# A last layer norm of 512 columns moved into the end of the state space stage and done in two halves of 256 columns

## The chip, the cores and the metric

The kernel runs on all 8 cores of one Trainium2 chip, the same program on each with its own inputs. The metric is the device time in microseconds of the slowest core. Each core has TensorE (PE, with its weight loads, PEld), VectorE (DVE), ScalarE (ACT), GpSimd (POOL) and SyncE (SP), which issues the DMAs here. Each engine works through its own instructions in order; semaphores are the only order between engines.

## The reference

The input is an image batch of 4 x 128 channels x 32 x 32. Six layers follow one another, most with a normalisation ahead and a residual around: a local attention in 5 x 5 windows, a non-local block with pooled keys, a causal attention with 8 heads over 1024 tokens, a mixture of 8 experts, a state space layer, and a second mixture of 8 experts. The case is about the end of the fifth layer, the norm, and the start of the sixth, here in a shortened form:

```python
y = jnp.moveaxis(ys, 0, 1) + Dp[None, None, :, None] * xs
y = _rmsnorm(y * jax.nn.silu(z), gnorm_w, 1e-05)
t = x + jnp.einsum('ble,de->bld', y, W_out)          # end of the state space layer
xf = (t - mean(t)) / jnp.sqrt(var(t) + 1e-05)        # over the 128 channels of a token
gate_logits = xf @ Wg + bg                           # two experts a token
out = sum over e of w_dense[:, e] * (gelu(xf @ W1[e] + b1[e]) @ W2[e] + b2[e])
```

W1[e] is 128 x 512 and W2[e] 512 x 128. Products that need more precision than one pass gives are made of a high part (rounded to the matmul's format) and a low part (the rest): three matmuls instead of one (`in_parts`, lines 307 to 311, printed as L309, L310 and L311). The subtraction that makes a low part is the helper `low` (L305), so all low parts carry that line.

## The kernel before

Two cores share an image. Each computes all 1024 tokens (columns) up to the state space stage, channels in partitions, and from there the output of its own 512 columns, `XO[:, HALF:N]`, in four chunks of 128 columns.

The stages follow each other in every engine's program: stages 1 to 3, norms, `experts1`, `norm(2)`, `stage5` (the state space layer), `norm(3)` and `experts2`. `end_stage` is a barrier: the engine drains, adds one to `stage_end`, and waits until all four engines have done so.

**The tail of `stage5`.** For each chunk j: TensorE makes the output of the scan (`outputs`, L1151 to L1158), DVE multiplies it by the gate (`gated`, L1679), ACT squares it, TensorE sums the squares and multiplies by the output weights (`tail`, L1171 and L1173), ACT takes the root and copies the product (`tail`, L2105 and L2106), DVE takes the reciprocal (`inverse`, L1684), TensorE spreads it over the partitions (`spread`, L1180), DVE multiplies and adds to XO (`added`, L1690 and L1691). Between these, DVE has pairs of low parts of the last mixture's weights by hand (`low_weights2`): those numbered 12 to 15 (experts 6 and 7, both weight matrices) stand between `added(0)` and `gated(3)`, and between `added(1)` and `inverse(3)`.

**`norm(3)`** works on all 512 columns at once: TensorE subtracts the mean by a matmul with `centre` (L792), ACT squares (L1903) while DVE copies the deviations (L1411), TensorE takes the variance (L797), ACT the root (L1914), DVE the reciprocal (L1434), TensorE spreads it (L803), DVE multiplies (L1439), TensorE makes the router's logits (L822), ACT the high part `xh` (L1928) and DVE the low part `xl` (L305). Between them TensorE has two groups of 3 matmuls that fill its time (`idle`, L722), and ACT loads its table for Exp through a dummy activation (L1925).

**`experts2`** makes 32 parts of h (8 experts x 4, index j), 512 columns each: `up(j)` on TensorE, gelu twice on ACT (L2049 and L2051), the low part of h on DVE (`low_h(j)`), and `down(j)` on TensorE four steps behind. TensorE makes six `up` ahead of the first `down`, while DVE works out the router (L1521 to L1540) from the logits. ACT makes part j only after `low_h(j - 4)`, and expert e's weights need their low parts (`wl_out`) ahead of its first `up` and `down`. POOL adds the experts' outputs to XO, DVE the last one (L1603), and SP then writes the output.

Of the kernel before, what the change touches and what calls it, by code (L numbers as in the profile page):

```python
# [5 lines left out]
ALU = mybir.AluOpType  # L6
# [86 lines left out]
def build(nc, A, out):  # L93
    ctx = ExitStack()
    with ctx:
# [469 lines left out]
        def _(pe):  # L565
# [408 lines left out]
            def experts2(m, k):  # L974
# [42 lines left out]
                end_stage(pe, k)  # L1017

            def stage5(k):
                wait_loaded(pe, MAMBA)  # L1020
# [197 lines left out]
                tail(3)  # L1218
                spread(2)
                spread(3)  # L1220
                end_stage(pe, k)

# [6 lines left out]
            norm(2, None, XO, BOTH, rms=True)  # L1229
            stage5(4)  # L1230
            norm(3, None, XO, OWN, moe=moe2)
            experts2(moe2, 5)

        @block.vector
        def _(dve):
# [343 lines left out]
            def experts2(m, k):  # L1579
                router(m, MOE2)  # L1580
                fc = m.chunks

                def low_h(j):
                    dve.wait_ge(g_out, m.j0 + j + 1)
                    low(dve, m.hl[:, j % 8, :], m.h[:, j % 4, :], m.hh[:, j % 8, :]).then_inc(h_out, 1)

                def weigh(e):
                    dve.wait_ge(dn_mm, m.u0 + e + 1)
                    dve.wait_ge(cb_out, e + 1)
                    wait(dve, xa_done, e - 1)  # L1590
                    dve.scalar_tensor_tensor(m.yw[:, e % 2, :], ps[:, 4 + e % 2, :], m.b2[:, e:e + 1], m.cb[:, e % 2, :],
                                             ALU.add, ALU.mult).then_inc(yw_out, 1)

                for j in range(m.steps):
                    low_h(j)
                    if j % fc == 0 and j // fc >= WEIGH_LAG:
                        weigh(j // fc - WEIGH_LAG)
                for e in range(E - WEIGH_LAG, E):
                    weigh(e)
                dve.wait_ge(yw_out, E)  # L1600
                dve.wait_ge(xa_done, E - 1)
                x = XO[:, m.cols[0]]
                dve.tensor_tensor(x, x, m.yw[:, (E - 1) % 2, :], ALU.add).then_inc(xa_done, 1)  # L1603
                end_stage(dve, k)
# [11 lines left out]
            def low_weights2(first, last):  # L1616

                m = moe2
                for n in range(first, last):
                    e, j = divmod(n, 2)  # L1620
                    l, w, h = ((m.w1l, m.w1, m.w1h), (m.w2l, m.w2, m.w2h))[j]
                    dve.wait_ge(wh_out, m.w0 + n + 1)
                    low(dve, l[:, e, :], w[:, e, :], h[:, e, :]).then_inc(wl_out, 1)

            def stage5(k):
# [60 lines left out]
                def added(j):  # L1686
# [3 lines left out]
                    link(dve.tensor_tensor(osb[:, x], osb[:, x], ps[:, TAIL_BANK[j], P:2 * P], ALU.mult))  # L1690
                    dve.tensor_tensor(x_own, x_own, osb[:, x], ALU.add)  # L1691

# [38 lines left out]
                added(0)  # L1731
                low_weights2(12, 14)
                gated(3)
                inverse(2)
                added(1)
                low_weights2(14, 2 * E)
                inverse(3)
                added(2)
                added(3)
                end_stage(dve, k)  # L1740

# [6 lines left out]
            norm(2, None, XO, BOTH, xr, rms=True)  # L1748
            stage5(4)
            norm(3, None, XO, OWN, XN, moe=moe2)  # L1750
            experts2(moe2, 5)

        @block.scalar
        def _(act):
# [285 lines left out]
            def experts2(m, k):  # L2040
# [24 lines left out]
                end_stage(act, k)  # L2065

            def stage5(k):
                v = {n: t[:].rearrange("p c h -> p (c h)") for n, t in small.items()}
# [68 lines left out]
                for j in range(OWN0):  # L2137
                    tail(j)
                    if j + 2 < OWN0:
                        square(j + 2)  # L2140
                end_stage(act, k)

# [6 lines left out]
            norm(2, None, XO, BOTH, rms=True)  # L2149
            stage5(4)  # L2150
            norm(3, None, XO, OWN, moe=moe2)
            experts2(moe2, 5)

        @block.gpsimd
        def _(pool):
# [101 lines left out]
            def stage5(k):  # L2257
# [36 lines left out]
                weigh_c(3)  # L2294
                end_stage(pool, k)

# [8 lines left out]
            experts1(moe1, 3)  # L2305
            stage5(4)
            experts2(moe2, 5)

# [85 lines left out]
```

## Time and profile before

| | us |
|---|---|
| median of 3 runs | 589.03 |
| the three runs | 586.56, 589.03, 654.57 |
| the profiled execution, its own time | 587.76 |
| its span on the slowest core, core 6 | 586.0 |
| spans of the other cores | 581.7 to 584.5 |
| granted TensorE clock, mean of each core | 0.979 to 0.991 |

The span goes from the first to the last instruction of a core; the execution's own time is 1.8 us longer than that of its slowest core. "Granted clock" is the share of TensorE's full 2.4 GHz that the chip gave it. In a timeline a line merges neighbouring instructions of one kind: start, time from the first start to the last end, line of the kernel, what is written and read, number of instructions; in brackets is the idle time of the engine ahead of it and what ended it. A float32 matmul is two instructions. The last fifth of the run is the state space stage (about 470 to 525.5 us on core 6), the norm, and the experts from 532.4 us to the end.

### The profile page before, as it was taken

What the parts mean: (1) busy time and instruction counts of PE and PEld (TensorE: products, weight loads), DVE (VectorE), ACT (ScalarE), POOL (GpSimd) and SP (SyncE); (2) the same over time, 40 slices, a digit from 0 to 9 for tenths busy, and PEclk for the clock granted to TensorE, in tenths of its full rate; (3) what the DMA queues carried; (4) which work ended last, traced back from release to release, by engine and by line L of the source; (5) the groups of instructions that cost most, each with busy time, mean ns of one, the idle gap of its engine ahead of it and who ended that gap; (6) DMA issues with size and microseconds to landing.
All of it is one profiled execution on the core that took longest, in us unless ns stands there. A gap on an engine that the chain in (4) does not pass through costs nothing.

```text
span 586.0 us, 11550 instructions; the slowest of 8 cores (581.7 to 586.0 us)
## 1 busy us (share of the span) xinstructions
PE 531.1 (91%) x4320; PEld 416.0 (71%) x4350; DVE 397.3 (68%) x762; ACT 380.0 (65%) x823; POOL 196.0 (33%) x249
## 2 busy tenths in 40 slices
PE   3878999999998887899999999999999799887997
PEld 2667888888864543667788888888666388455885
DVE  3667798898964354576778766766367877756665
ACT  4357788778775565577767566656566575537996
POOL 3333555465631341032233322223442004500223
PEclk9879999999999899999999999999999999999999
DMA  8600000000000000000000000020290000000000
GB/s 211 204 1 2 2 3 2 2 2 2 2 7 9 6 1 0 1 2 1 1 2 2 1 0 1 1 74 1 66 316 3 0 2 1 1 1 1 1 1 18
DMA packets 7546, 14.02 MB, mean 24 GB/s; under 512 B 3948, under 2 KB 5700, under 8 KB 7108
## 3 DMA queue, kind: packets, MB, share of 16 engines
q1 hardware_dynamic: 7492, 13.29, 7.3%
q8 instruction: 35, 0.57, 0.4%
q14 instruction: 19, 0.16, 0.1%
HBM read 12.76 MB, written 0.26 MB: 22 GB/s over the span
## 4 chain that ended last, share of the span: by engine, by line
PE 64%; issue 10%; POOL 9%; ACT 7%; DVE 6%; DMA 1%; SPq 1%; PEld 1%; PEldq 1%; DVEq 0%; ACTq 0%; POOLq 0%
PE ps L309 11%; PE ps L310 10%; PE ps L311 10%; PE ps L873 6%; PE ps L676 3%; POOL qm L2168 3%; POOL prob L2176 3%; PE ps L642 3%; PE ps L754 3%; PE ps L663 2%; PE ps L653 2%; DMA wmaskf<-in_wmask 1%; PE ps L792 1%; PE ps L797 1%; PE ps L578 1%
## 5 line engine op out<-in xcount | busy, mean ns | idle before, releaser
L2230 POOL TENSOR_SCALAR prob<-prob,rsum 128x128 f32<-128x128 f32 (+3 forms) x64 | 47.8, 748 | 135.9 <-DVE rsum L1475 135.9
L305 DVE TENSOR_TENSOR pTl<-ps,pTh 128x512 fp32r<-128x512 f32 (+2 forms) x96 | 50.4, 552 | 48.1 <-ACT pTh L1988 48.0
L1815 ACT ACTIVATE od<-ps 32x256 f32<-32x256 f32 x128 | 48.0, 375 | 33.8 <-PE ps L676 32.7
L1988 ACT ACTIVATE pTh<-ps 128x512 fp32r<-128x512 f32 (+2 forms) x96 | 43.6, 489 | 26.1 <-PE ps L873 24.7
L2176 POOL TENSOR_TENSOR prob<-prob,sum 128x512 f32<-128x512 f32 x32 | 34.4, 1075 | 72.4 <-DVE sum L1311 72.4
L1979 ACT ACTIVATE prob<-ps,nmax 128x128 f32<-128x128 f32 (+3 forms) x64 | 47.6, 744 | 8.4 <-DVE nmax L1468 8.0
L305 DVE TENSOR_TENSOR moe_hl<-moe_h,moe_hh 128x512 fp32r<-128x512 f32 x48 | 35.6, 742 | 19.0 <-ACT moe_hh L2051 16.7
L1468 DVE TENSOR_REDUCE nmax<-ps 128x1 f32<-128x128 f32 (+3 forms) x64 | 48.0, 749 | 0.2 <-PE ps L863 0.2
L873 PE MATMUL ps<-ident,prob 128*128 128x128 f32 x288 | 43.1, 277 | 0.9 <-POOL prob L2230 0.8
L642 PE MATMUL ps<-k,qm 64*64 64x64 f32 x1024 | 37.8, 225 | 4.6 <-issue 0.4
L642 PEld LDWEIGHTS ps<-k,qm 64*64 64x64 f32 x1024 | 33.4, 138 | 11.5 <-issue 11.5
L873 PEld LDWEIGHTS ps<-ident,prob 128*128 128x128 f32 x288 | 33.2, 141 | 10.2 <-POOL prob L2230 6.5
L309 PE MATMUL ps<-pTl,vh 128*128 128x512 f32 (+1 forms) x96 | 37.5, 391 | 1.1 <-DVE pTl L305 1.1
L2168 POOL TENSOR_TENSOR qm<-q,hmask 128x512 f32<-128x512 f32 x32 | 33.9, 1061 | 13.2 <-ACT q L1790 9.3
L676 PE MATMUL ps<-probT,vw 64*128 64x128 f32 x512 | 38.1, 289 | 0.1
L309 PE MATMUL ps<-xl,qh 128*128 128x512 f32 (+2 forms) x96 | 37.5, 391 | 0.0
L676 PEld LDWEIGHTS ps<-probT,vw 64*128 64x128 f32 x512 | 32.1, 191 | 4.8 <-issue 2.3
L663 PE MATMUL ps<-w,xband 128*128 128x128 f32 x256 | 35.2, 282 | 0.0
L1302 DVE TENSOR_REDUCE max<-ps 128x8 f32<-128x512 f32 x32 | 21.9, 686 | 19.0 <-PE ps L642 18.5
L310 PE MATMUL ps<-xh,ql 128*128 128x512 f32 (+2 forms) x96 | 33.3, 347 | 0.0
L311 PE MATMUL ps<-pTh,vh 128*128 128x512 f32 (+1 forms) x96 | 33.3, 346 | 0.0
L311 PE MATMUL ps<-xh,qh 128*128 128x512 f32 (+2 forms) x96 | 33.2, 346 | 0.0
(334 smaller groups left out, 1433.0 us busy)
## 6 DMA issues: line engine op xcount, KB each, us to landing
moe_w<-in_moe_w SPq DMA_DIRECT2D x2, 2048.0 KB, 11.6
X<-in_x SPq DMA_DIRECT2D x4, 512.0 KB, 8.7
wqkvT<-in_wqkv SPq DMA_DIRECT2D x1, 1536.0 KB, 10.5
moe_w<-in_moe_w SPq DMA_DIRECT2D x2, 512.0 KB
wmaskf<-in_wmask SPq DMA_DIRECT2D x1, 768.0 KB, 7.5
cwb<-in_cwb SPq DMA_DIRECT2D x1, 640.0 KB, 5.2
self<-in_sel SPq DMA_DIRECT2D x1, 512.0 KB, 6.7
wproj<-in_wproj SPq DMA_DIRECT2D x1, 512.0 KB, 9.6
```

The lines of the kernel that those rows point to most:

```text
L305: return eng.tensor_tensor(dst, whole, high.bitcast(F32), ALU.subtract)
L309: pe.matmul(dst, wh, xl, start=start, stop=False)
L310: pe.matmul(dst, wl, xh, start=False, stop=False)
L311: return pe.matmul(dst, wh, xh, start=False, stop=stop)
L642: mm = pe.matmul(ps[half, n % 2, s * KB:(s + 1) * KB].rearrange("p (x y) -> p x y", y=WIN), qm[half, n % 2, j, :, :].rearrange("p h q -> p ...
L676: mm = pe.matmul(ps[:, 4 + u, m * P:(m + 1) * P], vw[keys, n % 2, m, :], probT[keys, n % 2, m, :], start=True, stop=True)
L873: mm = pe.transpose(ps[:, 4 + bank, m * P:(m + 1) * P], prob_keys(s, first + m, 1), ident[:])
L1468: dve.tensor_reduce(nmax2[:, s % 8:s % 8 + 1], banks.rearrange("p b k -> p (b k)")[:, 0:(t + 1) * P], AX.X, ALU.max, negate=True).then_inc ...
L1815: ins = act.activation(od[r, n % 2, :, :, :].rearrange("p h s q -> p s h q"), own, ACT.Copy)
L2168: pool.tensor_tensor(qm[:, n % 2, :, :, :], q.unsqueeze(2).broadcast_to([P, NB, H0 // 2, QB]), hmask[:].unsqueeze(1).unsqueeze(3).broadcas ...
L2176: pool.tensor_tensor(pr, pr, sum0[:, n % 2, :].unsqueeze(2).broadcast_to([P, NB, KB]), ALU.mult)\
L2230: pool.tensor_scalar(pr, pr, rsum2[:, s % 4:s % 4 + 1], 1.0, ALU.mult, ALU.mult).then_inc(nm_done, 1)
```

## The change

`norm(3)` is gone as a stage, and so is the barrier ahead of it. Its work stands at the end of `stage5`, in two halves (h = 0 and 1) of 256 columns, each with its own semaphore steps and its own PSUM banks (0 and 4 for the first, 3 and 6 for the second):

- TensorE: `own_mean(0)` stands between the spreads of chunks 2 and 3 and waits for the sum of chunk 1; `own_variance(0)`, `own_mean(1)`, `own_spread(0)`, `own_variance(1)`, `own_logits(0)`, `own_spread(1)` and `own_logits(1)` follow the spread of chunk 3. The filler matmuls are left out.
- DVE: `added` now signals each chunk's sum (`xo_done`). Behind the last of them stand deviations 0, reciprocal 0, the memset, deviations 1, product 0, reciprocal 1, product 1, and the low part of all 512 columns.
- ACT: square 0, root 0, square 1, root 1, the dummy Exp with its table load, and the high part of all 512 columns.
- The low parts of weights 12 to 15 leave the tail of `stage5` on DVE. In `experts2` two of them follow `low_h(1)` and two `low_h(3)`.
- POOL's barrier at the end of `stage5` is left out too. The last stage's barrier number becomes 4.

In each engine's list of stages `stage5(4)`, `norm(3, ...)` and `experts2(moe2, 5)` become `stage5(None)` and `experts2(moe2, 4)`. The rest of the diff:

```diff
--- before.py
+++ after.py
@@ -1016,6 +1016,37 @@
                     down(j)
                 end_stage(pe, k)
 
+            def own_mean(h, bank):
+
+                pe.wait_ge(xo_done, 2 + 2 * (h + 1))
+                x = slice(HALF + h * 2 * P, HALF + (h + 1) * 2 * P)
+                pe.matmul(ps[:, bank, 0:2 * P], centre[:], XO[:, x], start=True, stop=True).then_inc(mean_mm, 1)
+
+            def own_variance(h, bank):
+
+                pe.wait_ge(sq_done, NORM_TILES[3] + h + 1)
+                for m in range(2):
+                    mm = pe.matmul(ps[:, bank, m:m + 1], sq[:, h, m * P:(m + 1) * P], avg[:, 0:1], start=True, stop=True)
+                mm.then_inc(var_mm, 1)
+
+            def own_spread(h, bank):
+
+                pe.wait_ge(rstd_ready, NORM_TILES[3] + h + 1)
+                for m in range(2):
+                    mm = pe.matmul(ps[:, bank, m * P:(m + 1) * P], rstd[:, h, m:m + 1].broadcast_to([P, P]), ident[:],
+                                   start=True, stop=True)
+                mm.then_inc(rb_mm, 1)
+
+            def own_logits(h):
+
+                pe.wait_ge(xn_done, NORM_OUT[3] + h + 1)
+                for m in range(2):
+                    at = 2 * h + m
+                    mm = pe.matmul(ps[:, 7, at * E:(at + 1) * E], XN[:, HALF + at * P:HALF + (at + 1) * P], moe2.wg[:],
+                                   start=True, stop=True)
+                if h == 1:
+                    mm.then_inc(lg_mm, 1)
+
             def stage5(k):
                 wait_loaded(pe, MAMBA)
 
...
@@ -1217,8 +1248,16 @@
                 spread(1)
                 tail(3)
                 spread(2)
+                own_mean(0, 0)
                 spread(3)
-                end_stage(pe, k)
+                own_variance(0, 4)
+                own_mean(1, 3)
+                own_spread(0, 4)
+                own_variance(1, 6)
+                wait_loaded(pe, MOE2)
+                own_logits(0)
+                own_spread(1, 6)
+                own_logits(1)
 
             stage1()
             stage2(0)
...
@@ -1593,6 +1631,8 @@
 
                 for j in range(m.steps):
                     low_h(j)
+                    if j in (1, 3):
+                        low_weights2(11 + j, 13 + j)
                     if j % fc == 0 and j // fc >= WEIGH_LAG:
                         weigh(j // fc - WEIGH_LAG)
                 for e in range(E - WEIGH_LAG, E):
...
@@ -1621,6 +1661,22 @@
                     l, w, h = ((m.w1l, m.w1, m.w1h), (m.w2l, m.w2, m.w2h))[j]
                     dve.wait_ge(wh_out, m.w0 + n + 1)
                     low(dve, l[:, e, :], w[:, e, :], h[:, e, :]).then_inc(wl_out, 1)
+
+            def own_deviations(h, bank):
+
+                dve.wait_ge(sq_done, NORM_TILES[3] + h + 1)
+                dve.tensor_copy(dev[:, h, 0:2 * P], ps[:, bank, 0:2 * P])
+
+            def own_inverse(h):
+
+                dve.wait_ge(std_done, NORM_TILES[3] + h + 1)
+                dve.reciprocal(rstd[:, h, 0:2], nstd[:, h, 0:2]).then_inc(rstd_ready, 1)
+
+            def own_normed(h, bank):
+
+                dve.wait_ge(rb_mm, NORM_BACK[3] + h + 1)
+                x = slice(HALF + h * 2 * P, HALF + (h + 1) * 2 * P)
+                dve.tensor_tensor(XN[:, x], dev[:, h, 0:2 * P], ps[:, bank, 0:2 * P], ALU.mult).then_inc(xn_done, 1)
 
             def stage5(k):
                 v = {n: t[:].rearrange("p c h -> p (c h)") for n, t in small.items()}
...
@@ -1688,7 +1744,7 @@
                     x = slice(j * P, (j + 1) * P)
                     x_own = XO[:, HALF + j * P:HALF + (j + 1) * P]
                     link(dve.tensor_tensor(osb[:, x], osb[:, x], ps[:, TAIL_BANK[j], P:2 * P], ALU.mult))
-                    dve.tensor_tensor(x_own, x_own, osb[:, x], ALU.add)
+                    dve.tensor_tensor(x_own, x_own, osb[:, x], ALU.add).then_inc(xo_done, 1)
 
                 dve.wait_ge(a_ready, 1)
                 steps(0)
...
@@ -1729,15 +1785,21 @@
                 gated(2)
                 inverse(1)
                 added(0)
-                low_weights2(12, 14)
                 gated(3)
                 inverse(2)
                 added(1)
-                low_weights2(14, 2 * E)
                 inverse(3)
                 added(2)
                 added(3)
-                end_stage(dve, k)
+                own_deviations(0, 0)
+                own_inverse(0)
+                dve.memset(moe2.rows[:, :, PARTS * E:], 0.0)
+                own_deviations(1, 3)
+                own_normed(0, 4)
+                own_inverse(1)
+                own_normed(1, 6)
+                dve.wait_ge(xh_done, NORM_OUT[3] + 1)
+                low(dve, xl[:, HALF:N], XN[:, HALF:N], xh[:, HALF:N]).then_inc(xl_done, 1)
 
             stage1()
             stage2(0)
...
@@ -2064,6 +2125,16 @@
                 copy_spread(E - 1)
                 end_stage(act, k)
 
+            def own_square(h, bank):
+
+                act.wait_ge(mean_mm, NORM_TILES[3] + h + 1)
+                act.activation(sq[:, h, 0:2 * P], ps[:, bank, 0:2 * P], ACT.Square).then_inc(sq_done, 1)
+
+            def own_root(h, bank):
+
+                act.wait_ge(var_mm, NORM_TILES[3] + h + 1)
+                act.activation(nstd[:, h, 0:2], ps[:, bank, 0:2], ACT.Sqrt, bias=eps5[:]).then_inc(std_done, 1)
+
             def stage5(k):
                 v = {n: t[:].rearrange("p c h -> p (c h)") for n, t in small.items()}
                 act.wait_ge(nm_ready, 1)
...
@@ -2138,7 +2209,13 @@
                     tail(j)
                     if j + 2 < OWN0:
                         square(j + 2)
-                end_stage(act, k)
+                own_square(0, 0)
+                own_root(0, 4)
+                own_square(1, 3)
+                own_root(1, 6)
+                act.activation(warm[:, 1:2], eps5[:], ACT.Exp)
+                act.wait_ge(xn_done, NORM_OUT[3] + 2)
+                act.activation(xh[:, HALF:N], XN[:, HALF:N], ACT.Copy).then_inc(xh_done, 1)
 
             stage1()
             stage2(0)
...
@@ -2292,7 +2368,6 @@
                     weigh_state(i)
                 weigh_c(2)
                 weigh_c(3)
-                end_stage(pool, k)
 
             pool.memset(avg[:], 1.0 / C)
             pool.memset(ones[:], 1.0)
```

## Rows read from the trace of the kernel before

**Rows 1.** page, part 1: busy us (share of the span) xinstructions
```profile
PE 531.1 (91%) x4320; PEld 416.0 (71%) x4350; DVE 397.3 (68%) x762; ACT 380.0 (65%) x823; POOL 196.0 (33%) x249
```

**Rows 2.** chain of waits, core 6, end of state space stage: start, us, what
```profile
523.03 0.60 DVE moe_w1l L305
...
524.36 0.50 PE ps L1180 x2
...
525.21 0.29 DVE XO L1691
525.58 1.14 PE ps L792 x2
```

**Rows 3.** timeline, core 6, TensorE: start, us, instructions [idle before <-releaser]
```profile
522.82 0.39 PE L1180 MATMUL ps<-ident,yrs 128*128 128x128 f32 x2
...
527.46 1.05 PE L797 MATMUL ps<-avg,sq 128*128 128x1 f32 x8
...
529.07 1.16 PE L803 MATMUL ps<-ident,rstd 128*128 128x128 f32 x8
...
532.40 0.50 PE L309 MATMUL ps<-xl,moe_w1h 128*128 128x512 f32 x1 [0.33 <-DVE xl L305]
...
542.16 0.39 PE L309 MATMUL ps<-moe_hl,moe_w2h 128*128 128x512 f32 x1
```

**Rows 4.** windows, core 6: stretch, its us, busy (xinstructions) by engine, PEclk, DMA, GB/s
```profile
534.00:540.00 6.00, 3.84 (x18) 2.30 (x17) 4.30 (x13) 5.99 (x11) 0.00 (x0) 1.00 0.00 0
540.00:550.00 10.00, 10.00 (x44) 8.11 (x44) 5.38 (x8) 9.20 (x16) 1.69 (x1) 1.00 0.00 1
```

**Rows 5.** timeline, core 6, DVE
```profile
520.83 0.42 DVE L1679 TENSOR_TENSOR dev<-ps,sz 128x256 f32<-128x256 f32 x1
...
524.15 0.15 DVE L1684 RECIPROCAL yrs<-gstd 128x1 f32<-128x1 f32 x1
...
528.84 0.18 DVE L1434 RECIPROCAL rstd<-nstd 128x4 f32<-128x4 f32 x1 [0.65 <-ACT nstd L1914]
...
530.27 0.69 DVE L1439 TENSOR_TENSOR XN<-dev,ps 128x512 f32<-128x512 f32 x1 [1.03 <-PE ps L803]
...
538.08 0.69 DVE L305 TENSOR_TENSOR moe_hl<-moe_h,moe_hh 128x512 fp32r<-128x512 f32 x1 [0.46 <-ACT moe_hh L2051]
...
540.89 0.69 DVE L305 TENSOR_TENSOR moe_hl<-moe_h,moe_hh 128x512 fp32r<-128x512 f32 x1 [0.95 <-ACT moe_hh L2051]
...
582.84 0.69 DVE L1603 TENSOR_TENSOR XO<-XO,moe_yw 128x512 f32<-128x512 f32 x1
```

**Rows 6.** timeline, core 6, ACT
```profile
523.18 0.27 ACT L2106 ACTIVATE XN<-ps 128x128 f32<-128x128 f32 x1
526.80 0.60 ACT L1903 ACTIVATE sq<-ps 128x512 f32<-128x512 f32 x1 [3.36 <-PE ps L792]
528.54 0.26 ACT L1914 ACTIVATE nstd<-ps,eps 128x4 f32<-128x4 f32 x1 [1.14 <-PE ps L797]
528.83 1.28 ACT L1925 ACT_TABLE_LOAD   x1
530.12 0.20 ACT L1925 ACTIVATE warm<-eps 128x1 f32<-128x1 f32 x1
530.99 0.63 ACT L1928 ACTIVATE xh<-XN 128x512 fp32r<-128x512 f32 x1 [0.67 <-DVE XN L1439]
```

**Rows 7.** windows, core 7 (first row) and core 5 (second)
```profile
523.00:526.00 3.00, 3.00 (x13) 2.36 (x14) 0.40 (x2) 1.75 (x3) 0.00 (x0) 0.50 0.00 0
...
531.00:533.00 2.00, 2.00 (x6) 1.54 (x6) 1.79 (x9) 1.99 (x5) 0.00 (x0) 0.50 0.00 0
```

**Rows 8.** timeline, core 7 (TensorE), then core 5 (TensorE, DVE)
```profile
525.04 1.91 PE L803 MATMUL ps<-ident,rstd 128*128 128x128 f32 x8
...
529.10 0.50 PE L309 MATMUL ps<-xl,moe_w1h 128*128 128x512 f32 x1 [0.33 <-DVE xl L305]
...
579.58 0.69 DVE L1603 TENSOR_TENSOR XO<-XO,moe_yw 128x512 f32<-128x512 f32 x1
```

More of the change, by code:

```diff
@@ L1229, in _ @@
             norm(2, None, XO, BOTH, rms=True)
-            stage5(4)
-            norm(3, None, XO, OWN, moe=moe2)
-            experts2(moe2, 5)
+            stage5(None)
+            experts2(moe2, 4)
         @block.vector
@@ L1748, in _ @@
             norm(2, None, XO, BOTH, xr, rms=True)
-            stage5(4)
-            norm(3, None, XO, OWN, XN, moe=moe2)
-            experts2(moe2, 5)
+            stage5(None)
+            experts2(moe2, 4)
         @block.scalar
@@ L2149, in _ @@
             norm(2, None, XO, BOTH, rms=True)
-            stage5(4)
-            norm(3, None, XO, OWN, moe=moe2)
-            experts2(moe2, 5)
+            stage5(None)
+            experts2(moe2, 4)
         @block.gpsimd
@@ L2305, in _ @@
             experts1(moe1, 3)
-            stage5(4)
-            experts2(moe2, 5)
+            stage5(None)
+            experts2(moe2, 4)
 def kernel(**inputs):
```

## Prediction

> **What bounds the kernel now.** I read the page first: TensorE is busy for 91% of the span and the others for 33 to 68% [rows 1], so time has to be looked for where TensorE waits. Then I read the chain of waits of core 6, the core that sets the time, from 500 us on, the timelines of DVE, ACT and PE over 519 to 543 us, and windows for the share and the clock of TensorE. All times below are on core 6's clock before the change.
>
> Four parts follow one another. Up to 525.50 the tail of the state space stage turns out its last two columns of chunks. The chain there runs through DVE: after the sum of chunk 1 DVE makes two low parts of expert weights, and only then the reciprocal that TensorE spreads for chunk 3, after which chunk 3 is multiplied and added [rows 2]. From 525.58, right behind that last sum, comes the norm: mean, square, variance, root, reciprocal, spread, product, high part, low part, each waiting for the one before; the first expert matmul starts at 532.40 [rows 3]. From 534 to 540 ACT is the bound, busy 5.99 of 6.00 us; from 540 on TensorE is, busy 10.00 of 10.00 [rows 4]. So whatever makes xl ready sooner moves the start of gelu, and the end with it. The end follows the first expert matmul by a fixed distance: 582.84 + 0.69 − 532.40 = 51.13 us [rows 3, 5].
>
> **The barrier is worth nearly nothing.** The last sum ends at 525.21 + 0.29 = 525.50 and the mean starts at 525.58 [rows 2]. A wait on that sum alone would leave about the same 0.08. What the change can gain is (a) the low parts out of DVE's queue and (b) a norm whose last link is 256 columns wide, with the first half beside it.
>
> **(a) The low parts leave the tail.** Of the four moved (about 0.60 us each from start to start), the first two end as chunk 3's product with the gate is released and delay nothing; I count 0. The last two fill DVE from 523.03 to the reciprocal at 524.15 [rows 2, 5]. Without them the reciprocal waits for ACT, whose copy ends at 523.18 + 0.27 = 523.45 [rows 6], and starts at 523.48. It gains 0.67 and not 1.2: ACT is late next. The spread that follows needs TensorE free: the one before it started at 522.82 [rows 3], then the first half's mean is put in between. That needs the sum of chunk 1 (523.03), starts at 523.11 and occupies TensorE for 0.43, so it is out of the way at 523.54; the spread starts at 523.48 + 0.21 = 523.69, as before (524.15 to 524.36) [rows 2, 5]. Chunk 3 is then added at 525.50 − 0.67 = 524.83.
>
> **(b) The norm by halves.** None of the 256-column pieces is in the trace except one on DVE: 0.42 for a product from PSUM against 0.69 at 512 columns [rows 5]. The others I take between the nearest forms. Mean: 0.50 for two instructions of 128 columns (the spread of chunk 3) and 1.14 for two of 512 [rows 2]; so each 128 columns add 0.21 to a fixed 0.29, 256 columns take 0.71, and they occupy TensorE for some 0.43 of it. Square: 0.27 at 128 and 0.60 at 512, so 0.40 [rows 6]. Variance, four instructions instead of eight: 1.05 becomes 0.60. Spread, likewise: 1.16 becomes 0.71 [rows 3]. Root 0.26 and reciprocal 0.18 stay [rows 5, 6]. A hand-over between engines is 0.03 to 0.09, as between the rows.
>
> First half: mean 523.11 to 523.81, square 523.90 to 524.30, variance from 524.36 (behind the spread) to 524.96, root to 525.25. DVE reads the deviations only behind the last sum, 524.77 to 525.19, then the reciprocal 525.28 to 525.46. It is thus nearly done when the second starts.
> Second half: mean 524.91 to 525.61; square 525.70 to 526.10; the first half's spread stands ahead of the variance in TensorE's queue (525.52, occupied until 525.96) and is out in time; variance 526.16 to 526.76; root 526.79 to 527.05; reciprocal 527.08 to 527.26. Here a wait is added: the first half's logits stand ahead of this spread and wait for the first half's product, which DVE does behind the second deviations, 526.48 to 526.90. The logits go at 526.98 and occupy TensorE 0.4, so the spread starts at 527.38 instead of 527.32 and ends at 528.09. Product 528.12 to 528.54. Before, it ended at 530.27 + 0.69 = 530.96 [rows 5]. **Gain: 2.4 us**, 0.67 from (a) and 1.75 from the halves: second mean to second product is 3.63 us instead of 5.38.
>
> The high part, the low part, the router and the two table loads behind it are unchanged in form and 512 wide, so all shifts by 2.4. One cover just holds: ACT's table load for Exp sits between the root and the high part. Before it ran 528.83 to 530.11, its first use ended at 530.32 and the high part started at 530.99 [rows 6]. After, root end 527.05 + 1.28 + 0.20 = 528.55, exactly when the product ends. A faster norm could bring no more than this.
>
> In sentences of its own: the Trainium skill, ScalarE: Activation LUTs, "What ACT_TABLE_LOAD costs", gives a switch 1283 ns plus a drain of about 1380 ns, 2.66 us in all. By that rule, as an estimate, the high part would wait until about 529.9 and the sum would be a gain of 1.0. The trace does not agree on this path: the use starts 0.01 after the load ends [rows 6].
>
> **The low parts inside the experts.** DVE makes two behind the low part of h number 1 and two behind number 3. Number 2 ran 538.08 to 538.77 and becomes 538.74 to 539.43; number 4 ran 540.89 to 541.58 and becomes about 541.13 to 541.82 [rows 5]. Queued behind them are only these. Number 2 is read by TensorE first at 542.16 [rows 3], 2.7 us after it is there; number 4 is read some 3 us after. The weights themselves belong to experts 6 and 7, some 25 us later. Cost 0; with the cover gone it would be up to 4 × 0.60 = 2.4 us, the whole gain.
>
> **SP and POOL.** No DMA is moved. SP's queue waits only for the last expert sum, and POOL has no work between the two stages (x0 in [rows 4]); its barrier cost nothing and its removal brings nothing.
>
> **Sum.** Span 586.0 − 2.4 = 583.6; the execution's own time is 587.76, so 585.3 by this, called 585.4. The three runs (586.56, 589.03, 654.57) have their median 1.27 above the profiled one; the profiled one lies between the two lower ones, so I keep to it. All forms at their lower ends gain 3.1 and at their upper ends 0.9: 584.7 to 586.9.
>
> **Rivals.**
> *TensorE at 1.2 GHz in the norm.* The filler matmuls of the norm are gone. Core 7 shows such a norm: a granted clock of 0.50, the level of 1.2 GHz, over 523 to 526, and the spread 1.91 instead of 1.16 [rows 7, 8], behind a tail in which TensorE waited for the reciprocal. It had its fillers, so they do not prevent it. In the second half it costs 0.38 for the spread, 0.34 for the variance by the same ratio, 0.43 for the mean and up to 0.3 for the logits ahead: the gain falls to 0.9 to 1.3, time 586.5 to 586.9. If it falls only in the expert stage it costs nothing: core 5 ran at 0.50 over 531 to 533, yet needed 579.58 − 529.10 = 50.48 from first expert matmul to the start of the last sum, core 6 50.44 [rows 3, 5, 7, 8], since ACT is the bound there. The Trainium skill, TensorE: Matmul & The Clock Gate, "What's actually happening", calls the lower clock the default that activity lifts; by that rule fewer fillers make this rival likelier in more cores.
> *Slower than before.* The low clock of the norm lasts on past the ACT-bound start into the stretch from 540, where every matmul counts. The price is one more us per us of work (at 2.4 GHz) issued there, on top of 1.3. It decides from 1.1 us of such work on; 3 us of it give 585.4 + 1.3 + 3 = 589.7. Against it: cores 5 and 6 show full clock by then.
> *The low parts are not hidden* behind ACT's bound: up to 587.8, no change. Against it are the 2.7 us of slack.
> *The table load holds ACT longer than its row.* If its first use had to wait once more as long as the load itself, 1.28 us, the high part would start at 529.83, the gain would be 1.15 and the time 586.6. Against it: the use starts 0.01 us after the load [rows 6]. It is the rule of the Trainium skill, ScalarE: Activation LUTs, named above.
>
> **Numbers.** Forecast 0.66; clock in the norm 0.20; slower 0.05; low parts uncovered 0.04; table load 0.02; a gain above 3.1 through an order I misjudge 0.03. The time is that of the first. The range takes in the bounds, the clock case and the 1.2 us by which the undisturbed runs lie either side of the profiled one: 582.9 to 588.2. Two per cent, about what a measurement of this kernel can tell from no change, is 11.8 us; every case lies within it but for something outside this account: faster 0.01, same 0.97, slower 0.02.
>
> **What would show it.** Right: last reciprocal of the tail about 0.7 earlier and started by ACT; 3.6 us from second mean to second product; the high part starting as the Exp load's first use ends; no wait of TensorE or ACT for low parts of h numbers 2 and 4; 51.1 us from first expert matmul to the end. Wrong: a norm as long as before (clock, or the logits holding up the spread), a longer distance from first expert matmul to the end, or the tail's chain not moving because ACT ends later than 523.45.

## Result and profile after

The changed kernel's median is 583.6 us (582.47 to 587.51, 20 runs), against 586.91 us, the median of 20 runs of the kernel before. Two of those 20 took 654 us, because the chip has a second, slower state that comes and goes whatever the kernel; the ratio goes by the other runs. It is 0.9959, 95% interval 0.9943 to 0.9974: 2.4 us less, within 2% as forecast. A second set gave 0.9962 (0.9940 to 0.9984). The medians lie further apart, 3.3 us, and the means without the two runs, 586.58 and 584.08, lie 2.5 apart; the ratio is the figure to go by. The forecast was a gain of 2.4 us, 585.4 us in a range of 582.9 to 588.2. The time is 1.8 us lower than 585.4: 0.85 of that is the level it was worked from (587.76 for one execution, where 20 runs have a median of 586.91), and the rest comes of the medians being 3.3 and not 2.4 apart.

The page of the profiled execution, its span and part 1, which answers to [rows 1]:

```profile
span 582.8 us, 11540 instructions; the slowest of 8 cores (578.5 to 582.8 us)
...
PE 534.4 (92%) x4316; PEld 421.3 (72%) x4346; DVE 397.8 (68%) x765; ACT 379.7 (65%) x825; POOL 195.7 (34%) x249
```

The slowest core is core 0 this time. DVE's timeline there (start, us, instructions, idle time ahead), which answers to [rows 5]:

```profile
519.12 0.42 DVE L1735 TENSOR_TENSOR dev<-ps,sz 128x256 f32<-128x256 f32 x1 [1.17 <-PE ps L1189]
...
521.77 0.16 DVE L1740 RECIPROCAL yrs<-gstd 128x1 f32<-128x1 f32 x1 [0.45 <-ACT XN L2177]
...
522.83 0.29 DVE L1747 TENSOR_TENSOR XO<-XO,XN 128x128 f32<-128x128 f32 x1
523.04 0.42 DVE L1668 COPY dev<-ps 128x256 f32<-128x256 f32 x1
...
527.32 0.42 DVE L1679 TENSOR_TENSOR XN<-dev,ps 128x256 f32<-128x256 f32 x1 [1.86 <-PE ps L1036]
...
535.52 1.28 DVE L305 TENSOR_TENSOR moe_hl<-moe_h,moe_hh 128x512 fp32r<-128x512 f32 x2
...
537.93 0.68 DVE L305 TENSOR_TENSOR moe_hl<-moe_h,moe_hh 128x512 fp32r<-128x512 f32 x1
```

The last reciprocal of the tail starts 521.77 − 519.12 = 2.65 us after chunk 3's product with the gate, released by ACT, as forecast; before it was 524.15 − 520.83 = 3.32 [rows 5]. The low parts of h numbers 2 and 3 follow the first pair of moved low parts (535.52, two merged), number 4 the second pair.

TensorE's timeline of the same core, which answers to [rows 3]:

```profile
521.37 0.70 PE L1023 MATMUL ps<-XO,centre 128*128 128x256 f32 x2
521.99 0.49 PE L1211 MATMUL ps<-ident,yrs 128*128 128x128 f32 x2
522.54 0.61 PE L1029 MATMUL ps<-avg,sq 128*128 128x1 f32 x4
523.18 0.70 PE L1023 MATMUL ps<-XO,centre 128*128 128x256 f32 x2
...
524.35 0.61 PE L1029 MATMUL ps<-avg,sq 128*128 128x1 f32 x4
525.23 0.99 PE L1045 MATMUL ps<-moe_wg,XN 128*128 128x8 f32 x4 [0.27 <-DVE XN L1679]
526.08 1.20 PE L1036 MATMUL ps<-ident,rstd 128*128 128x128 f32 x4
...
529.18 0.80 PE L309 MATMUL ps<-xl,moe_w1h 128*128 128x512 f32 x1 [0.36 <-DVE xl L305]
```

The first half's mean stands between two spreads and is out of the way. Both means take 0.70 and both variances 0.61, as interpolated. But the first logits take 0.99 and the second spread 1.20; in core 1 below, at the full clock, they take 0.58 and 0.69. Windows over the core show why (stretch, its us, busy by engine PE, PEld, DVE, ACT, POOL, then the granted clock, DMA share and GB/s):

```profile
522.00:524.50 2.50, 2.40 (x15) 1.77 (x14) 1.88 (x8) 1.03 (x3) 0.00 (x0) 1.00 0.00 0
524.50:528.00 3.50, 2.71 (x13) 2.36 (x14) 1.17 (x4) 1.97 (x4) 0.00 (x0) 0.60 0.00 0
528.00:531.50 3.50, 3.14 (x10) 2.58 (x11) 2.82 (x10) 2.16 (x4) 0.00 (x0) 0.50 0.02 5
531.50:540.00 8.50, 7.12 (x33) 5.54 (x32) 7.20 (x16) 8.15 (x15) 0.00 (x0) 0.97 0.00 0
```

TensorE's granted clock falls from 1.00 to 0.50 (1.2 GHz) between the second variance and the first logits, where TensorE waits for DVE, and is back at full before 534. In core 1 the norm ran at the full clock. There, DVE's product of chunk 3 with the gate and its second product of the norm:

```profile
516.82 0.42 DVE L1735 TENSOR_TENSOR dev<-ps,sz 128x256 f32<-128x256 f32 x1 [1.17 <-PE ps L1189]
...
524.10 0.42 DVE L1679 TENSOR_TENSOR XN<-dev,ps 128x256 f32<-128x256 f32 x1 [0.94 <-PE ps L1036]
```

TensorE:

```profile
520.88 0.70 PE L1023 MATMUL ps<-XO,centre 128*128 128x256 f32 x2
...
522.93 0.58 PE L1045 MATMUL ps<-moe_wg,XN 128*128 128x8 f32 x4 [0.27 <-DVE XN L1679]
523.37 0.69 PE L1036 MATMUL ps<-ident,rstd 128*128 128x128 f32 x4
...
525.96 0.55 PE L309 MATMUL ps<-xl,moe_w1h 128*128 128x512 f32 x1 [0.78 <-DVE xl L305]
```

and ACT, which answers to [rows 6]:

```profile
522.98 1.28 ACT L2216 ACT_TABLE_LOAD   x1
524.27 0.20 ACT L2216 ACTIVATE warm<-eps 128x1 f32<-128x1 f32 x1
524.55 0.63 ACT L2218 ACTIVATE xh<-XN 128x512 fp32r<-128x512 f32 x1
```

Here the chain is as worked out: from the second mean (520.88) to the end of the second product (524.52) 3.64 us, forecast 3.63; the Exp load's first use ends at 524.47, the high part starts at 524.55. The cover just holds.

One measure serves all that follows: **D**, from the start of DVE's product of chunk 3 with the gate (519.12 above) to the first expert matmul (529.18 above), 10.06 us here. The second measure is **T**, from the first expert matmul to the end of the last sum. Over the eight cores of each profile:

| kernel | D at full clock | D, mean of 8 | cores at 1.2 GHz in the norm | T |
|---|---|---|---|---|
| before | 11.57 | 12.21 | 3 | 51.13 |
| before, second profile | 11.56 | 12.17 | 2 | 51.13 |
| changed | 9.14 | 9.73 | 6 | 51.13 |
| changed, second profile | 9.14 | 9.66 | 7 | 51.13 |

A core whose TensorE falls to 1.2 GHz in the norm is called a low-clock core below, and "at full clock" is said of the norm alone. In the three other cores of the changed kernel the clock fell too, just behind the norm: core 1's granted clock was 0.50 for some 3 us from its first expert matmuls on, and T stayed 51.12. T is 51.12 to 51.17 in all 32 cores. So the whole change lies in D: 12.19 less 9.70 is 2.5 us, about the 2.4 us of the ratio. The spans say the same: averaged over all cores and the runs that the second ratio uses they are 582.24 us before and 579.94 after, 2.3 less.

### The profile page after: what moved, and what is told of

Read it like the earlier page. It is cut to its first block, busy times and chain, and to the rows that moved or that the text cites. A ratio compares the mean times of both kernels' runs of the same rounds, so it can differ in the third digit from the quotient of the medians.

```text
span 582.8 us, 11540 instructions; the slowest of 8 cores (578.5 to 582.8 us)
## 1 busy us (share of the span) xinstructions
PE 534.4 (92%) x4316; PEld 421.3 (72%) x4346; DVE 397.8 (68%) x765; ACT 379.7 (65%) x825; POOL 195.7 (34%) x249
## 4 chain that ended last, share of the span: by engine, by line
PE 64%; issue 10%; POOL 9%; ACT 8%; DVE 6%; DMA 1%; SPq 1%; PEld 1%; PEldq 1%; DVEq 0%; ACTq 0%; POOLq 0%
PE ps L309 11%; PE ps L310 10%; PE ps L311 10%; PE ps L873 6%; PE ps L676 3%; POOL qm L2244 3%; POOL prob L2252 3%; PE ps L642 3%; PE ps L663 2%; PE ps L754 2%; PE ps L653 2%; DMA wmaskf<-in_wmask 1%; ACT prob L1926 1%; PE ps L578 1%; PE ps L792 1%
```

## Experiments

**Low parts moved alone.** The norm and the barrier as before.

```diff
                 added(0)
-                low_weights2(12, 14)
                 gated(3)
                 inverse(2)
                 added(1)
-                low_weights2(14, 2 * E)
                 inverse(3)
...
                     low_h(j)
+                    if j in (1, 3):
+                        low_weights2(11 + j, 13 + j)
```

> The kernel before with the four low parts (weights 12 to 15) moved into the expert stage, norm and barrier as before. Measure: D, from the start of DVE's product of chunk 3 with the gate to the first expert matmul; before it is 11.57 us in cores whose TensorE keeps 2.4 GHz. Theory: the last reciprocal starts 2.65 instead of 3.32 us after that product, released by ACT, so D = 11.57 - 0.67 = 10.90, and the distance from the first expert matmul to the last sum's end stays 51.13. Rival (the low parts were hidden in the tail already, by ACT or TensorE): D stays 11.57. Rival (they are not hidden in the expert stage): 51.13 grows by up to 2.4.

D was 10.90 or 10.91 in all eight cores, T 51.12 to 51.14. Core 0, DVE's product of chunk 3 with the gate and the last reciprocal of the tail, 2.65 us later:

```profile
516.70 0.42 DVE L1681 TENSOR_TENSOR dev<-ps,sz 128x256 f32<-128x256 f32 x1 [1.18 <-PE ps L1158]
...
519.35 0.16 DVE L1686 RECIPROCAL yrs<-gstd 128x1 f32<-128x1 f32 x1 [0.45 <-ACT XN L2106]
```

TensorE, from the mean to the first expert matmul:

```profile
520.78 1.12 PE L792 MATMUL ps<-XO,centre 128*128 128x512 f32 x2 [0.73 <-DVEq L439]
...
527.60 0.50 PE L309 MATMUL ps<-xl,moe_w1h 128*128 128x512 f32 x1 [0.33 <-DVE xl L305]
```

The low parts cost the tail 0.67 us, and nothing where they went. All eight cores kept the full clock.

> The version with only the low parts moved, now timed. Its profile had D = 10.90 in all eight cores, 0.67 less than the kernel before at full clock. Theory: the time is 0.67 us to 1.3 us below the kernel before (0.1 to 0.2%), the upper figure if the shorter tail also keeps the clock up. Rival (the clock in the tail decides more than the queue): 2 us or more, as much as the whole change.

The ratio was 0.9969 (0.9948 to 0.9989), 1.8 us less than the kernel before, with an interval of 0.6 to 3.1; its profile again had D = 10.90 or 10.91 in eight cores of eight. By the mean of D the move is worth 12.19 − 10.90 = 1.3 us: 0.67 by the queue, and 0.6 because none of the 16 cores fell to 1.2 GHz in the norm, against 5 of 16 before. (Two of them were at 1.2 GHz for some 3 us in the expert stage, at no cost to T.) The interval covers this and does not exclude the 2 us of the rival. The spans averaged over all cores are narrower: 581.31 against 582.35 us in the same set, 1.0 less, which fits 0.67 to 1.3 and speaks against 2.

**Low parts put back into the changed kernel.** The reverse edit on the changed kernel.

```diff
                 added(0)
+                low_weights2(12, 14)
                 gated(3)
                 inverse(2)
                 added(1)
+                low_weights2(14, 2 * E)
                 inverse(3)
...
                     low_h(j)
-                    if j in (1, 3):
-                        low_weights2(11 + j, 13 + j)
```

> The changed kernel with the four low parts put back into the tail at their old places. Theory: the reciprocal of chunk 3 is at 3.32 us again instead of 2.65 and D grows by 0.67, from 9.14 to 9.81 in a core at full clock (10.0 to 10.7 in one at 1.2 GHz). Rival (with two halves the tail is no longer on the path): D stays 9.14.

D was 9.80 in the two cores at full clock and 10.51 to 10.72 in six at 1.2 GHz. The tail is on the path with either norm. T was not 51.13 everywhere: 51.73 to 51.94 in five of these six. Core 2, windows:

```profile
520.00:526.00 6.00, 4.82 (x23) 4.18 (x22) 2.60 (x9) 2.76 (x5) 0.00 (x0) 0.61 0.01 3
526.00:530.00 4.00, 4.00 (x10) 3.11 (x10) 3.35 (x13) 3.85 (x7) 0.00 (x0) 0.50 0.00 0
530.00:534.00 4.00, 3.31 (x14) 2.40 (x13) 2.08 (x3) 3.35 (x7) 0.00 (x0) 0.81 0.00 0
```

By these windows the low clock lasted 10 us, well into the expert stage, where in core 0 of the changed kernel it was 7; the first matmul that reads the turned router weights (L990) then came 8.1 us after the first expert matmul instead of 7.35, and the end was as much later.

**No barrier, nothing else.** `end_stage` behind the state space stage is left out on all four engines, and `added` signals as in the changed kernel. Cut to TensorE's part:

```diff
-                end_stage(pe, k)
...
+                if c == 3:
+                    pe.wait_ge(xo_done, 6)
```

> The kernel before without the barrier between the state space stage and the norm; TensorE's mean waits for the sum of chunk 3 instead, all else as before (one norm of 512 columns, low parts in the tail, fillers). Theory: the barrier was worth nothing, D stays 11.57 within 0.1 us at full clock. Rival (drain and barrier cost a few tenths): D falls by 0.2 or more.

D was 11.47 or 11.48 in seven cores, 0.10 less than before: the mean starts 0.03 sooner, and the square follows the mean's start after 1.16 us (core 1) instead of 1.22. The barrier was worth a tenth of a microsecond. Core 6 was a low-clock core, with D = 14.05 and T = 51.67.

**The fillers of the norm left out of the kernel before.**

```diff
-                    idle(3 if one else 1 - i, spare)
+                    idle(0 if one else 1 - i, spare)
...
-                idle(3, spare)
+                idle(0 if one else 3, spare)
```

> The kernel before without the six filler matmuls of the last norm. In the profile of the kernel before, three cores of eight had TensorE at 1.2 GHz in the mean and the variance, none in the last spread's end, the logits or the first expert matmul; in the changed kernel six of eight have the last spread at 1.20 us instead of 0.69 and a slow first expert matmul. Theory (the missing fillers let the clock fall late in the norm): here more than three cores show slow logits or a slow first expert matmul, and the mean of D over the cores is above that of before with fillers (12.21) or about equal, as the fillers themselves cost nothing. Rival (the clock falls from what came ahead, the tail): as many slow cores as before, in the mean and variance.

The clock fell in all eight cores, D was 13.63 to 14.11 (mean 13.70, against 12.19) and T 51.51 to 51.93. Core 2, windows:

```profile
523.00:525.00 2.00, 1.54 (x8) 1.45 (x7) 0.54 (x2) 0.41 (x2) 0.00 (x0) 0.50 0.00 0
...
529.00:531.00 2.00, 2.00 (x7) 1.81 (x8) 1.25 (x6) 0.37 (x2) 0.00 (x0) 0.50 0.04 8
...
535.00:537.00 2.00, 2.00 (x11) 1.41 (x9) 1.07 (x3) 1.89 (x4) 0.00 (x0) 0.80 0.00 0
537.00:539.00 2.00, 1.31 (x8) 0.99 (x6) 0.64 (x2) 1.82 (x4) 0.00 (x0) 1.00 0.00 0
```

From 523 to 535, twelve microseconds, the clock was at 0.50. So the six fillers were worth 1.5 us of D, and up to 0.8 of T beside it. The change removed them too; with halves the fall comes later, but it comes. That it comes later because TensorE's waits are shorter is likely, but no run shows it.

**Logits behind the second spread.** On the changed kernel.

```diff
-                own_logits(0)
                 own_spread(1, 6)
+                own_logits(0)
                 own_logits(1)
```

> The changed kernel with the logits of the first half behind the second half's spread in TensorE's queue instead of ahead of it. D is the time from the start of DVE's product of chunk 3 with the gate to the first expert matmul. Theory: in cores at 1.2 GHz the logits took 0.94 to 0.99 us and held the spread 0.6 us after its reciprocal; that goes, and D falls from 10.0 to about 9.4. In cores at full clock it gains no more than 0.1 (9.14 to 9.05), since ACT's table load for Exp ends just as the product does: the high part is then released by ACT itself. Rival (the queue order does nothing, the spread waits for its reciprocal): D stays 10.0 and 9.14. Rival (table load not at the edge): full-clock cores fall by more than 0.1.

D was 9.57 or 9.58 in six low-clock cores and 9.06 or 9.07 in the two at full clock (9.45 on average). Core 0, at 1.2 GHz there, TensorE:

```profile
522.25 0.61 PE L1029 MATMUL ps<-avg,sq 128*128 128x1 f32 x4
523.50 1.19 PE L1036 MATMUL ps<-ident,rstd 128*128 128x128 f32 x4 [0.64 <-DVE rstd L1673]
524.48 1.74 PE L1045 MATMUL ps<-moe_wg,XN 128*128 128x8 f32 x8
```

and ACT:

```profile
524.47 0.20 ACT L2216 ACTIVATE warm<-eps 128x1 f32<-128x1 f32 x1
525.18 0.63 ACT L2218 ACTIVATE xh<-XN 128x512 fp32r<-128x512 f32 x1 [0.51 <-DVE XN L1679]
```

The spread now starts as its reciprocal ends, at 1.2 GHz all the same. The queue order cost 0.07 at full clock (0.06 was forecast) and up to 0.5 at the low one, where D came to 9.57 and not to the 9.4 expected. At full clock the two now end together: in core 3 the product at 525.02 and the first use of the Exp table at 525.05, where the high part starts. A faster norm would run into the table load.

**Fillers in the gaps of the halves.** On the changed kernel, 8 filler matmuls.

```diff
                 own_variance(0, 4)
+                idle(1, 1)
                 own_mean(1, 3)
                 own_spread(0, 4)
                 own_variance(1, 6)
+                idle(2, 1)
                 own_logits(0)
                 own_spread(1, 6)
+                idle(3, 1)
                 own_logits(1)
+                idle(2, 1)
```

> The changed kernel with eight filler matmuls in the gaps of TensorE in the two halves (1 behind the first variance, 2 ahead of the first logits, 3 behind the second spread, 2 behind the last logits). In the changed kernel's profile six cores of eight had the last spread at 1.2 GHz. Theory (the low clock comes of TensorE's idle gaps there): two cores or fewer have a slow last spread, D is 9.14 to 9.3 in the others, mean over the cores below 9.5 instead of 9.73. Rival (the clock falls from what came ahead of it, or fillers are too little): four or more cores still slow, mean of D 9.7 or more since fillers at 1.2 GHz also stand in the way.

D was 9.13 to 9.15 in all eight cores, 0.6 better than the changed kernel on average. So the fillers hold the clock over the norm. But T was 52.70 to 52.75 in five of the cores, which was not expected. Core 3, TensorE, at its wait for the router weights:

```profile
532.50 0.40 PE L917 MATMUL ps<-identb,moe_rows 128*128 128x128 bf16 x4
534.49 0.67 PE L990 MATMUL ps<-moe_wT,sel 128*128 128x512 f32 x1 [1.59 <-ACT moe_wT L2077]
534.96 0.63 PE L309 MATMUL ps<-moe_hl,moe_w2h 128*128 128x512 f32 x1
```

and a window of it:

```profile
535.00:537.00 2.00, 2.00 (x6) 1.62 (x5) 1.78 (x4) 1.76 (x4) 0.00 (x0) 0.50 0.00 0
```

The clock fell behind the next wait, 1.59 us long, and there it costs more: from this point TensorE is the bound [rows 4], and T grew by 1.6.

**The clock held over both waits.**

```diff
                 own_variance(0, 4)
+                idle(1, 1)
                 own_mean(1, 3)
                 own_spread(0, 4)
                 own_variance(1, 6)
-                own_logits(0)
+                idle(2, 1)
                 own_spread(1, 6)
+                own_logits(0)
+                idle(1, 1)
                 own_logits(1)
+                idle(3, 1)
...
                 turn_weights(m, 0)
+                idle(6, 7)
                 pe.wait_ge(wT_out, moe1.tiles + 1)
```

> The changed kernel with the first half's logits behind the second spread and with fillers in TensorE's gaps: 1 behind the first variance, 2 behind the second, 1 between the logits, 3 behind them, and 6 while TensorE waits for the expert weights of the router (wT). With fillers in the norm alone all eight cores kept 2.4 GHz there (D = 9.14), but five fell at the wait for wT, 7 us later, and lost 1.6 us in the stretch in which TensorE is the bound. Theory (the clock falls in whichever gap is left, and the fillers at the wait close the last one): D = 9.05 to 9.1 in all cores and 51.13 from the first expert matmul to the end in at least seven; time 0.5 to 1.0 us below the changed kernel. Rival (the fall at wT comes whatever TensorE does there): several cores with 52.7 again and a time equal to the changed kernel's.

D was 9.06 or 9.07 and T 51.12 to 51.15, in all eight cores. The ratio to the kernel before is 0.9936 (0.9914 to 0.9958). The changed kernel, run beside it, had 0.9962; the two intervals overlap. By D the gain over it is 9.70 − 9.07 = 0.6 us, and the spans averaged over all cores fall by as much, from 579.94 to 579.21. But the time is that of the slowest core, and by the means of the runs that the ratios use it fell by 1.7 us, from 584.50 (12 runs) to 582.84 (7 runs), more than the 0.5 to 1.0 expected: the slowest core now lies 1.8 us above the mean of the cores, where it is 2.8 in the changed kernel and 3.0 in the kernel before. A low-clock core that is also late sets the time, so on the slowest core the clock may weigh more than on the mean. That this is all of the difference is not shown.

**High and low part of xn by halves too,** on top of that; ACT's part of the edit, DVE's low part goes likewise.

```diff
+                for h in range(2):
+                    x = slice(HALF + h * 2 * P, HALF + (h + 1) * 2 * P)
+                    act.wait_ge(xn_done, NORM_OUT[3] + h + 1)
+                    act.activation(xh[:, x], XN[:, x], ACT.Copy).then_inc(xh_done, 1)
...
```

> The version with the clock held, and the high and low parts of xn by halves too: the second half of 256 columns takes 0.42 on ACT instead of 0.63 and 0.42 on DVE instead of 0.69, the first half of the high part fits behind the table load. Theory: D falls by another 0.4 to 0.5, to about 8.6, and the time with it. Rival (ACT, bound by its table load, has no room for the first half's high part): D falls by 0.27 only, what DVE saves, or not at all.

D was 8.80 or 8.81 in all cores, 0.27 less: the rival's figure. Core 0, ACT:

```profile
523.11 1.28 ACT L2224 ACT_TABLE_LOAD   x1
524.40 0.20 ACT L2224 ACTIVATE warm<-eps 128x1 f32<-128x1 f32 x1
524.51 0.70 ACT L2228 ACTIVATE xh<-XN 128x256 fp32r<-128x256 f32 x2
```

Both halves of the high part stand behind the table load, 0.70 for the two, because at full clock the product is ready as the load ends. ACT saves nothing and DVE 0.27. The ratio is 0.9926 (0.9899 to 0.9954), the lowest measured; that this version beats the one above is shown by D, not by the times.

**Six more operations of a low part's form in the expert stage.** Their results are not used.

```diff
                     low_h(j)
+                    if j == 1:
+                        dve.wait_ge(wh_out, m.w0 + 16)
+                        for dst in (XN[:, 0:HALF], sq[:, 0, :], sq[:, 1, :], dev[:, 0, :], dev[:, 1, :], xl[:, 0:HALF]):
+                            low(dve, dst, m.w1[:, 7, :], m.w1h[:, 7, :])
                     if j in (1, 3):
                         low_weights2(11 + j, 13 + j)
```

> The changed kernel with six more operations of a low part's form on DVE behind h number 1 in the expert stage, 3.6 us more, their result unused. Theory: the low part of h number 2 had 2.7 us of slack to its reader; with 3.6 us more it is late by about 0.9 to 1.6 us, and the distance from the first expert matmul to the last sum's end grows from 51.13 by that much or less, to 51.5 to 52.7 (a core whose clock falls may show more). It shows that the cover of the moved work is some 2.7 us and not endless. Rival (the cover is wide, DVE is far from the path): 51.13 stays. Rival (every low part counts): plus 3.6, 54.7.

T was 52.16 to 52.21 in all eight cores, 1.05 more. Core 0, TensorE, the first `down` that reads h number 2:

```profile
541.21 0.50 PE L309 MATMUL ps<-moe_hl,moe_w2h 128*128 128x512 f32 x1 [0.76 <-DVE moe_hl L305]
```

It waits for DVE now, and so does ACT, which may make part 6 only after this low part:

```profile
541.25 0.69 ACT L2114 ACTIVATE moe_h<-ps,moe_b 128x512 f32<-128x512 f32 x1 [1.12 <-DVE moe_hl L305]
```

Six operations add 3.6 us, of which 1.05 come through: the two moved ones had 2.6 us of cover left, 2.7 by the forecast.

**The unchanged kernels once more.**

> The changed kernel once more, as a second profile of its clock and for its time beside the versions below. Expected: about 0.4% below the kernel before; distance from the first expert matmul to the last sum's end 51.13 where the clock recovers early and up to 51.9 where it does not (as in the version with the low parts in the tail); four or more cores with the last spread at 1.2 GHz if the low clock is typical of it, two or fewer if the first profile was an accident.

Seven cores of eight were low-clock cores, D 9.38 to 10.00, and 9.14 in the eighth; T 51.13 or 51.14 in all. The low clock is typical of the changed kernel.

> The kernel before once more, for a second profile of TensorE's clock in its last norm. In the first, three cores of eight ran the norm at 1.2 GHz and had D = 12.88, 12.89 and 14.09 instead of 11.57. Theory (the clock falls in some cores at TensorE's waits in the tail, whatever the norm's fillers do): between one and five cores are slow again. Rival (the first profile was an accident; as in the version with the low parts moved, all cores keep the clock): none is slow, and the gain of the changed kernel by D is 11.57 less 9.7, 1.9 us, not 2.5.

Two were low-clock cores, D = 13.98 and 14.03; six had 11.56 or 11.57.

## Why the prediction was right, and where it was wrong

- **Tail, gain 0.67: right.** 2.65 against 3.32 in both directions of the edit. ACT is late next, as said.
- **Barrier, nearly nothing: right.** 0.10 measured by itself. In the changed kernel the mean starts 0.05 behind the last sum instead of 0.08.
- **Halves, gain 1.75: right at full clock.** 3.64 us from the second mean to the second product, and D = 9.14 against 11.57, a gain of 2.43. Link by link, the second mean starts 4.06 us behind the product with the gate instead of 4.75, and from there to the second product it is 3.64 instead of 5.38; behind it nothing changed (1.44 in both). The interpolated pieces were each within 0.02, and the logits ahead of the spread cost 0.07. No run changed the halves alone: their share is read from this chain and is what the other edits leave. The table load sits on the edge, and it is what stopped the halved high part.
- **Moved low parts, cost 0: right.** T stayed; the cover of 2.7 us measured 2.6.
- **"TensorE at 1.2 GHz in the norm", chance 0.20: the step that failed.** It is the usual case, 13 cores of 16. Its size was off too: I priced it as if it covered the second mean and variance (a gain of only 0.9 to 1.3), but it begins behind the second variance and takes 0.24 to 0.92 of D, 0.56 over all 16 cores. From "it had its fillers, so they do not prevent it" I took it that their absence would matter little. Fillers do not prevent the fall in every core, 5 of 16 fell with them, but without them it was eight of eight.
- **Why the number held all the same: luck in part.** I compared with core 6, which was at full clock, and counted the low-clock norms of the kernel before at nothing. They cost it 0.62 on average (5 cores of 16, 1.3 to 2.5 each). The two omissions, 0.56 and 0.62, cancel, and nothing in the prediction said that they would. The gain of 2.4 is a sum of 2.43 by the chain and two clock effects of opposite sign. These are means over the cores; what each costs the slowest core, which sets the time, no run separates.
- **The range.** Its lower end, 582.9, does not follow from the terms named: 584.7 less 1.2 is 583.5. The median, 583.6, lies above both, but only just.
- **POOL idle between the stages: right, but not by the row named.** [rows 4] starts at 534, inside the experts. In core 6's trace POOL has no instruction from 515 to 534 either.
- **"In the expert stage it costs nothing": true only of the case it was read from.** A low clock that ends early is hidden behind ACT (changed kernel, T 51.13 in 16 cores). One that lasts cost 0.4 to 0.8, and one that begins at the wait for the router weights 1.6. So the rival "slower than before" has a working mechanism, but not in the changed kernel; and even with 1.6 us of it, D and T together (9.14 + 52.74) stay below those of the kernel before (11.56 + 51.13).
- **Two rules.** The Trainium skill, TensorE: Matmul & The Clock Gate, "What's actually happening", holds that activity lifts the clock and idleness lets it fall. The runs agree: 8 low-clock cores of 8 without fillers in the norm of 512 columns, 0 of 8 with fillers in the gaps of the halves. The Trainium skill, ScalarE: Activation LUTs, "What ACT_TABLE_LOAD costs", adds a drain of about 1380 ns to each load. On this path the traces show none, and they decide: before (core 6) and after (core 1) the load starts 0.03 and 0.02 us after the root ends, and its first use 0.01 us after the load.

What stays open: why the version with only the low parts moved kept its clock in 16 cores of 16 while the kernel before, with the same fillers, did not. TensorE's wait for the last reciprocal of the tail is 0.67 shorter there, but no run changed that wait alone.

## What to carry to other kernels

Work out a chain link by link from the rows, with the columns halved or doubled by interpolation, and it can be right to a few hundredths; but look at every core's clock, since a low-clock core of the kernel before is part of what a change competes with. Filler matmuls are part of what a stage is worth: who removes them, or shortens the work they stood in, should look for the next gap in which TensorE waits and for whether TensorE is the bound behind it. Splitting in halves pays as far as the next piece that doesn't split, here ACT's table load.

## What I had not expected of the hardware

Holding the clock in one gap moved its fall to the next: with fillers in the norm, five cores of eight fell at a wait of 1.59 us, at which no core of the kernel before had fallen (T 51.12 to 51.17 in 16 cores), and lost 1.6 us there. And six filler matmuls, 1.6 us of TensorE's time that lay beside other waits, were worth 1.5 us of D and up to 0.8 of T.
